# Products with V in fp32, each head and key tile in 32 rows of its own of the accumulation bank, without rests of probabilities and values; steps evicted by ScalarE and VectorE in turn

## The chip, the cores and the metric

The kernel runs on one core of one Trainium2 chip. The metric is the device time of one execution in microseconds (us). Before the change it is 620.19 us, the median of three runs (618.74 to 622.23).

Engines are named as in the profile: PE is TensorE's matmuls, PEld its weight loads, ACT is ScalarE, DVE is VectorE, POOL is GpSimd, SP the queue that issues transfers.

## The reference

One block of a small network on two sequences of 128 tokens with 512 features: cross attention to 2048 context rows, causal self attention over the 128 tokens, and a mixture of eight experts plus a shared one. All is fp32. The change touches the cross attention alone:

```python
N_HEADS, HEAD_DIM = 16, 32                    # x: (2, 128, 512), memory: (2, 2048, 512)
q = _split_heads(x @ wq.T + bq) / np.sqrt(HEAD_DIM)
k = _split_heads(memory @ wk.T + bk)
v = _split_heads(memory @ wv.T + bv)
logit = jnp.einsum('bhqd,bhkd->bhqk', q, k)
logit = jnp.where(m, -jnp.inf, logit)
weights = jax.nn.softmax(logit, axis=-1)
out = jnp.einsum('bhqk,bhkd->bhqd', weights, v)
```

## The kernel before

Every engine has its own program, written out by hand, and semaphores tie them together. The cross attention goes through four stages (two sequences times two halves of the heads, eight heads each). The list that `order(s)` returns sets the order of work of a stage for all engines alike: each engine walks through it and does its part of each entry.

- "K" and "V", eight chunks of 256 context rows each: PE projects keys and values. A chunk's values stand in PSUM; ACT copies them, rounded to fp32r, into the first half of `v_pk` (L964), and DVE subtracts that from the bank and writes the rest into the second half (L1157, `values_out`). So `v_pk` holds, for each key tile of 128 rows and each head, 32 columns of values and 32 columns of rests.
- "S", sixteen units of a head and half of the keys: PE makes scores (L637), DVE takes their maximum (L1117, 1024 wide). "E": ACT takes the exponentials into `prob` (L947). Scores have two places in PSUM.
- "A", 32 steps of two heads and two key tiles: PE transposes four tiles of 128x128 into one of `TB` = 3 banks `TP` (L663). ACT copies the bank, rounded to fp32r, to `pt` (L933), and after it DVE writes what the rounding left (L1192). So each step is evicted twice, first by ACT, then by DVE.
- "O", 32 steps, `LAG` = 3 steps after their "A": PE multiplies with the values (L678, `times_v`). The stationary operand is all of `v_pk` of two heads at one key tile, 128 columns (two heads, each with values and rests); the moving one is 256 columns of `pt` (both heads). A step has four such matmuls (two key tiles, each with rounded probabilities and with their rests). Half of each product, one head's values with the other head's probabilities, is not used. Eight steps (`GSTEPS`) fill the bank `O`; then ACT copies the useful halves to `oraw` in two copies of 64 rows (L921).
- At a stage's end a matmul with `fold` adds the rows of `oraw` that belong to one head (values and rests).

A transpose of step g waits until step g-3 has been evicted (`pt_out`), a product of step g until step g itself has, and an eviction until the place in `pt` (`PB` = 4 steps) has been read (`pv_mm`). `pt` also serves as the place where projected keys wait for their transfer.

The self attention that follows has products of another form, which the prediction reads: `self_transposes` (L766) makes four fp32 transposes of 128x128, and `self_times_v` (L775) makes four fp32 matmuls with 32 stationary and 128 moving columns, whose outputs go to rows `g*32` to `g*32+31` of the bank. All four of one call go to the same 32 rows.

Of the kernel before, what the change touches and what calls it, by code (L numbers as in the profile page):

```python
# [27 lines left out]
ALU = mybir.AluOpType  # L28
# [27 lines left out]

BSTEPS = 4
GSTEPS = 2 * BSTEPS  # L60
GROUPS = STAGE_STEPS // GSTEPS


# [6 lines left out]
LAG = 3  # L70
TB = 3
PTS = 3
PB = 4
KROWS = 3 * HD + 1

E = 8
# [5 lines left out]
def perceiver_kernel(nc, x, ctxT, mask, xwT, xbias, awT, abias, rowbias, gateT,  # L82
# [8 lines left out]
    with ctx:  # L91
        def sb(name, shape, dt=F32, scope=ctx):
            return scope.enter_context(nc.sbuf_tensor(name, shape, dt))
# [4 lines left out]
        def f32(ap):  # L98

            return ap.bitcast(F32)  # L100
# [28 lines left out]
        c_lo = sb("c_lo", [P, CS, IC, CK], F32R, att)  # L129
        qst = sb("qst", [P, OC, HPC, T], F32R, att)  # L130
        kst = sb("kst", [P, OC, HPC, S2], F32R, att)
        v_pk = sb("v_pk", [P, KT, HS, 2, HD], F32R, att)
        pt = sb("pt", [P, 2, 2, PB // 2, BANK], F32R, att)

        nmx = sb("nmx", [P, OC, 2, HPC], F32, att)
        den = sb("den", [P, OC, 2, HPC], F32, att)
# [6 lines left out]

        k_parts = [f32(pt[:, n]) for n in range(2)]

        def pt_part(g, part):

            return pt[:, g % PB // 2, part, g % 2, :]  # L150

        fac_rep = prob[:, 0, 0:2 * UNITS * HD].rearrange("p (a i l d) -> p a i l d", a=PAIRS, i=2, l=2)

# [8 lines left out]
        mask_r = pt[0:B, 1].rearrange("p l k f -> p (l k f)")  # L162
        mask_nan = sb("mask_nan", [B, 2], F32, att)
        att.close()

# [68 lines left out]
        v_mm, v_hi_out, v_out = sem("v_mm"), sem("v_hi_out"), sem("v_out")  # L234
        q_stacked = sem("q_stacked")

        s_mm, nmx_made, exp_done = sem("s_mm"), sem("nmx_made"), sem("exp_done")
        t_mm, pt_hi_out, pt_out, pv_mm, o_out = sem("t_mm"), sem("pt_hi_out"), sem("pt_out"), sem("pv_mm"), sem("o_out")
# [72 lines left out]
        def block_of(g):  # L311
            block = g // BSTEPS
            return block % PAIRS, block // PAIRS, g % BSTEPS

        def home(h):
            return prob[:, h // 2, h % 2 * 2 * BANK:(h % 2 + 1) * 2 * BANK]
# [226 lines left out]
        def _(pe):  # L543
# [106 lines left out]
            def transposes(s, g):  # L650
                p, half, j = block_of(g)
                if j == 0:
                    pe.wait_ge(exp_done, UNITS * s + HS * half + 2 * p + 2)
                if g >= TB:
                    pe.wait_ge(pt_out, s * STAGE_STEPS + g - TB + 1)
                elif g < 2:
                    pe.wait_ge(k_out, s * NCH + NCH - 1 + g)
                else:
                    pe.wait_ge(v_out, (s + 1) * NCH)
                for k in range(2):  # L660
                    for hl in range(2):
                        keys = slice((2 * j + k) * P, (2 * j + k + 1) * P)
                        mm = nc.tensor.transpose(TP[:, g % TB, (2 * k + hl) * P:(2 * k + hl + 1) * P],  # L663
                                                 home(2 * p + hl)[:, keys], ident[:, :])
                mm.then_inc(t_mm, 1)

            def times_v(s, g):
                p, half, j = block_of(g)
                pe.wait_ge(pt_out, s * STAGE_STEPS + g + 1)
                if g == 0:  # L670
                    pe.wait_ge(v_out, (s + 1) * NCH - 1)
                elif g % GSTEPS == 0:
                    pe.wait_ge(o_out, s * GROUPS + g // GSTEPS)
                at = p % 2 * 2 * P
                for k in range(2):
                    kt, pc = half * KT // 2 + 2 * j + k, slice(k * 2 * P, (k + 1) * 2 * P)
                    for part in range(2):
                        mm = nc.tensor.matmul(O[:, at:at + 2 * P],  # L678
                                              v_pk[:, kt, 2 * p:2 * p + 2, :, :].rearrange("p h n d -> p (h n d)"),
                                              pt_part(g, part)[:, pc], start=(j == 0 and k == 0 and part == 0),  # L680
                                              stop=(j == BSTEPS - 1 and k == 1 and part == 1))
                mm.then_inc(pv_mm, 1)

            def broadcast_factors(s):
# [188 lines left out]
        def _(act):  # L873
# [40 lines left out]
            def outputs_out(s, n):  # L914
                act.wait_ge(pv_mm, s * STAGE_STEPS + (n + 1) * GSTEPS)
                if n == 0 and s > 0:
                    act.wait_ge(fold_mm, s)
                p = n % 2 * 2
                for hl in range(2):
                    rows = slice(hl * 2 * HD, (hl + 1) * 2 * HD)  # L920
                    i = nc.scalar.copy(oraw[rows, n // 2, p:p + 2, :],  # L921
                                       O[rows, :].rearrange("p (b l t) -> p b l t", b=2, l=2)[:, :, hl, :])
                i.then_inc(o_out, 1)

            def probabilities_out(s, g):
                act.wait_ge(t_mm, s * STAGE_STEPS + g + 1)
                if g % 2 == 0 and g < PB:

                    for k in range(HPC):
                        act.wait_ge(k_stacked[k][g // 2], KST * 2 * (s + 1))  # L930
# [19 lines left out]
            def stage(s):  # L950
                last = s == STAGES - 1
                for what, n in order(s):
                    if what == "K":
                        if n + CS < NCH:
                            if n >= CS or s == 0:
                                load_c(s, n + CS)
                        elif not last:
                            load_c(s + 1, n + CS - NCH)
                        if n == 1 and not last:
                            load_w(s + 1)  # L960
                    elif what == "V":
                        act.wait_ge(v_mm, s * NCH + n + 1)
                        src = v_bank(n)
                        nc.scalar.copy(v_pk[:, 2 * n:2 * n + 2, :, 0, :],  # L964
                                       src.rearrange("p (k h d) -> p k h d", k=2, h=HS)).then_inc(v_hi_out, 1)
# [90 lines left out]
        def _(dve):  # L1056
# [94 lines left out]
                                                       bias_x[:, 1, oc:oc + 1], part[0][:, o], ALU.add, ALU.subtract)  # L1151
                i.then_inc(k_out, 1)

            def values_out(s, n):
                dve.wait_ge(v_hi_out, s * NCH + n + 1)
                src = v_bank(n)
                nc.vector.tensor_tensor(v_pk[:, 2 * n:2 * n + 2, :, 1, :], src.rearrange("p (k h d) -> p k h d", k=2, h=HS),  # L1157
                                        f32(v_pk[:, 2 * n:2 * n + 2, :, 0, :]), ALU.subtract).then_inc(v_out, 1)

            def normalise(s):  # L1160

# [18 lines left out]
            def stage(s):  # L1180
                for what, n in order(s):
                    if what == "K":
                        keys_out(s, n)
                    elif what == "V":
                        values_out(s, n)
                        if n + CS < NCH and (s > 0 or n > 0):
                            split_c(s, n + CS)
                    elif what == "S":
                        maximum(s, n)
                    elif what == "A":  # L1190
# [208 lines left out]
```

## Time and profile before

| | |
|---|---|
| median of three runs | 620.19 us (618.74 to 622.23) |
| profiled execution | 627.78 us, of it 626.0 us span from the first to the last instruction |
| mean granted TensorE clock | 0.975 |
| PE busy | 587.1 us, 94% of the span |
| DVE busy | 415.1 us, 66% |
| ACT busy | 302.4 us, 48% |

The trace comes from the profiled execution, which is 1.2% above the median. Matmuls are pipelined: one of 256 fp32r columns is recorded as 0.28 us long, while the next starts 0.12 us after it. So gaps between starts tell what PE spends, and a short wait hides behind the recorded end of the matmul before it. An fp32 matmul stands as two weight loads and two matmuls in the trace; an fp32 transpose and an fp32r matmul as one of each.

### The profile page before, as it was taken

To read this page: it belongs to the slowest core of one execution; us is meant where nothing else is said; L and a number is where in the kernel's file an instruction comes from. 1 tells how busy PE (TensorE), PEld (TensorE's weight loads), DVE (VectorE), ACT (ScalarE), POOL (GpSimd) and SP (SyncE) were. 2 spreads that over 40 slices of the span, in tenths; PEclk is the share of its full clock that TensorE was granted. 3 is DMA by queue.
4 is the path that set the end of the run, shared out by engine and by line. 5 is a ranking of instruction groups with operands and counts; after the bars stand their busy time and mean duration, and the time that the engine had idled before them with its cause. 6 is when DMAs were issued, how large, how long until landed. Compare 5 with 4: busy or idle time off the path is not lost.

```text
span 626.0 us, 10660 instructions
## 1 busy us (share of the span) xinstructions
PE 587.1 (94%) x4174; PEld 537.0 (86%) x4174; DVE 415.1 (66%) x614; ACT 302.4 (48%) x540; POOL 84.2 (13%) x90
## 2 busy tenths in 40 slices
PE   3998999999999999999989998799979999999997
PEld 3997988999989999889989886576659899999996
DVE  6546788568787677885766885635366676676652
ACT  3224488214687124884125884334244555555431
POOL 4300730100901004601000002003100000000000
PEclk9997999999999999999989998897979999999999
DMA  7878812297512489320566701932003555454400
GB/s 270 231 206 191 210 41 91 68 233 204 138 68 64 124 216 241 91 86 15 136 147 150 242 0 41 385 135 67 1 12 124 201 179 203 166 193 164 171 1 34
DMA packets 34661, 86.70 MB, mean 139 GB/s; under 512 B 5389, under 2 KB 12557, under 8 KB 30360
## 3 DMA queue, kind: packets, MB, share of 16 engines
q1 hardware_dynamic: 25338, 66.25, 36.0%
q10 hardware_dynamic: 9280, 19.86, 10.3%
q8 instruction: 29, 0.48, 0.3%
q14 instruction: 14, 0.11, 0.1%
HBM read 59.33 MB, written 1.59 MB: 97 GB/s over the span
## 4 chain that ended last, share of the span: by engine, by line
PE 66%; DVE 18%; ACT 6%; DMA 4%; issue 3%; SPq 2%; ACTq 1%; DVEq 0%
PE TP L550 25%; PE O L550 9%; PE S L550 8%; DVE nmx L1117 7%; PE S L556 6%; PE O L678 5%; PE TP L663 5%; DVE pt L1192 4%; ACT pt L933 2%; PE S L637 2%; ACT prob L947 2%; PE TP L556 2%; SPq L383 2%; PE S L753 2%; DVE v_pk L1157 1%
## 5 line engine op out<-in xcount | busy, mean ns | idle before, releaser
L947 ACT ACTIVATE prob<-S,nmx 128x1024 f32<-128x1024 f32 x64 | 71.5, 1117 | 61.5 <-DVE nmx L1117 61.5
L1192 DVE TENSOR_TENSOR pt<-TP,pt 128x512 fp32r<-128x512 f32 x128 | 84.2, 684 | 18.6 <-ACT pt L933 18.4
L550 PE MATMUL TP<-c_hi,w_hi 128*128 128x256 f32 x256 | 76.4, 298 | 10.3 <-DVE c_lo L1080 10.3
L678 PE MATMUL O<-pt,v_pk 128*128 128x256 f32 x512 | 85.2, 295 | 0.7
L663 PE MATMUL TP<-ident,prob 128*128 128x128 f32 x512 | 75.7, 275 | 6.8 <-DVE pt L1192 5.4
L1117 DVE TENSOR_REDUCE nmx<-S 128x1 f32<-128x1024 f32 x64 | 77.7, 1214 | 0.0
L550 PE MATMUL TP<-c_lo,w_hi 128*128 128x256 f32 x256 | 74.9, 293 | 0.0
L550 PE MATMUL TP<-c_hi,w_lo 128*128 128x256 f32 x256 | 74.9, 293 | 0.0
L678 PEld LDWEIGHTS O<-pt,v_pk 128*128 128x128 f32 x512 | 69.6, 190 | 5.8 <-DVE pt L1192 3.1
L933 ACT CAST pt<-TP 128x512 fp32r<-128x512 f32 x128 | 70.1, 591 | 6.2 <-PE TP L663 4.9
L663 PEld LDWEIGHTS TP<-ident,prob 128*128 128x128 f32 x512 | 57.3, 140 | 12.5 <-DVE pt L1192 7.3
L1227 DVE TENSOR_TENSOR e_lo<-eraw,e_hi 128x2048 fp32r<-128x2048 f32 x27 | 61.7, 2285 | 3.7 <-ACT e_hi L1003 3.7
L550 PE MATMUL TP<-x_hi,e_hi 128*128 128x256 f32 x216 | 61.8, 286 | 1.4 <-DVE x_lo L1285 1.4
L550 PEld LDWEIGHTS TP<-c_hi,w_hi 128*128 128x128 f32 x256 | 51.8, 202 | 12.1 <-issue 9.7
L550 PE MATMUL TP<-x_lo,e_hi 128*128 128x256 f32 x216 | 61.5, 285 | 0.0
L550 PE MATMUL TP<-x_hi,e_lo 128*128 128x256 f32 x216 | 61.5, 284 | 0.0
L1003 ACT CAST e_hi<-eraw 128x2048 fp32r<-128x2048 f32 x27 | 51.4, 1908 | 9.4 <-DMA eraw<-w 4.8
L550 PEld LDWEIGHTS TP<-c_lo,w_hi 128*128 128x128 f32 x256 | 51.6, 202 | 0.5
L550 PEld LDWEIGHTS TP<-c_hi,w_lo 128*128 128x128 f32 x256 | 51.6, 202 | 0.0
L637 PE MATMUL S<-kst,qst 97*128 97x512 f32 x128 | 43.8, 423 | 6.1 <-DMA kst<-mask_row 4.1
L550 PEld LDWEIGHTS TP<-x_hi,e_hi 128*128 128x128 f32 x216 | 41.7, 193 | 2.1 <-issue 1.8
L550 PEld LDWEIGHTS TP<-x_lo,e_hi 128*128 128x128 f32 x216 | 41.7, 193 | 0.3
(163 smaller groups left out, 1236.3 us busy)
## 6 DMA issues: line engine op xcount, KB each, us to landing
eraw<-w SPq DMA_DIRECT2D x27, 1024.0 KB, 4.8
kst<-pt SPq DMA_DIRECT2D x192, 128.0 KB, 3.3
craw<-ctxT ACTq DMA_DIRECT2D x29, 512.0 KB, 3.7
wraw<-xwT ACTq DMA_DIRECT2D x8, 512.0 KB, 5.3
craw<-ctxT SPq DMA_DIRECT2D x3, 512.0 KB, 8.1
qst<-q_parts SPq DMA_DIRECT2D x18, 64.0 KB
prob<-xwT SPq DMA_DIRECT2D x1, 1024.0 KB, 9.0
q_parts<-prob SPq DMA_DIRECT2D x2, 512.0 KB, 4.3
```

Source lines behind the costliest of these rows:

```text
L383: sp.dma_start(f32(kst[at:at + HD, :, g, (n - 1) * CK:(n + 1) * CK]), k_parts[n // 2 % 2][rows, part]).then_inc(k_stacked[g][n // 2 % 2], 16)
L550: mm = nc.tensor.matmul(out_ap, l, r, start=(ic == 0 and n == 0), stop=(ic == IC - 1 and n == 2))
L556: mm = nc.tensor.matmul(out_ap, a(ic), b(ic), start=(ic == 0), stop=(ic == IC - 1))
L637: mm = nc.tensor.matmul(S[:, 2 * (u % 2) + n, :], qst[0:KROWS, h // HPC, h % HPC, :], kst[0:KROWS, h // HPC, h % HPC, keys], start=True, s ...
L663: mm = nc.tensor.transpose(TP[:, g % TB, (2 * k + hl) * P:(2 * k + hl + 1) * P], home(2 * p + hl)[:, keys], ident[:, :])
L678: mm = nc.tensor.matmul(O[:, at:at + 2 * P], v_pk[:, kt, 2 * p:2 * p + 2, :, :].rearrange("p h n d -> p (h n d)"), pt_part(g, part)[:, pc] ...
L933: nc.scalar.copy(pt_part(g, 0), TP[:, g % TB, :]).then_inc(pt_hi_out, 1)
L947: nc.scalar.activation(home(h), S[:, 2 * (u % 2):2 * (u % 2) + 2, :].rearrange("p n k -> p (n k)"), ACT.Exp, bias=nmx[one], accum_out=den[ ...
L1003: nc.scalar.copy(e_hi(slot)[:, k], eraw[:, k]).then_inc(e_hi_made, 1)
L1117: nc.vector.tensor_reduce(nmx[:, h // HPC, half, h % HPC:h % HPC + 1], S[:, 2 * (u % 2):2 * (u % 2) + 2, :].rearrange("p n k -> p (n k)"), ...
L1192: nc.vector.tensor_tensor(pt_part(n, 1), TP[:, n % TB, :], f32(pt_part(n, 0)), ALU.subtract).then_inc(pt_out, 1)
L1227: nc.vector.tensor_tensor(e_lo(slot)[:, k], eraw[:, k], f32(e_hi(slot)[:, k]), ALU.subtract).then_inc(e_made, 1)
```

## The change

`v` holds the values once, in fp32, and `pt` the transposed probabilities once, in fp32; there are no rests. A step of "O" has four fp32 matmuls of 32 stationary columns (one head's values at one key tile) and 128 moving columns. Each of the four (two heads, two key tiles) writes 32 rows of its own of the bank `O`, and the two key tiles of a head are added later by `fold`, as values and rests were. All four pairs of heads fit the bank side by side, so it is filled in 16 steps and copied to `oraw` in one copy of 128 rows. A step is evicted once: even steps by ACT, odd ones by DVE. `pt` has 8 places.

```diff
-GSTEPS = 2 * BSTEPS
+GSTEPS = PAIRS * BSTEPS
-PB = 4
+PB = 8
-        v_pk = sb("v_pk", [P, KT, HS, 2, HD], F32R, att)
-        pt = sb("pt", [P, 2, 2, PB // 2, BANK], F32R, att)
+        v = sb("v", [P, KT, HS, HD], F32, att)
+        pt = sb("pt", [P, 2, PB // 2, BANK], F32, att)
+        def wait_pt(eng, s, g):
+            eng.wait_ge(pt_out[g % 2], (s * STAGE_STEPS + g) // 2 + 1)
...
             def times_v(s, g):
                 p, half, j = block_of(g)
-                pe.wait_ge(pt_out, s * STAGE_STEPS + g + 1)
+                wait_pt(pe, s, g)
...
-                at = p % 2 * 2 * P
                 for k in range(2):
-                    kt, pc = half * KT // 2 + 2 * j + k, slice(k * 2 * P, (k + 1) * 2 * P)
-                    for part in range(2):
-                        mm = nc.tensor.matmul(O[:, at:at + 2 * P],
-                                              v_pk[:, kt, 2 * p:2 * p + 2, :, :].rearrange("p h n d -> p (h n d)"),
-                                              pt_part(g, part)[:, pc], start=(j == 0 and k == 0 and part == 0),
-                                              stop=(j == BSTEPS - 1 and k == 1 and part == 1))
+                    kt = half * KT // 2 + 2 * j + k
+                    for hl in range(2):
+                        rows, at = slice((2 * hl + k) * HD, (2 * hl + k + 1) * HD), (2 * k + hl) * P
+                        mm = nc.tensor.matmul(O[rows, p * T:(p + 1) * T], v[:, kt, 2 * p + hl, :], pt_of(g)[:, at:at + P],
+                                              start=(j == 0), stop=(j == BSTEPS - 1))
                 mm.then_inc(pv_mm, 1)
...
-                p = n % 2 * 2
-                for hl in range(2):
-                    rows = slice(hl * 2 * HD, (hl + 1) * 2 * HD)
-                    i = nc.scalar.copy(oraw[rows, n // 2, p:p + 2, :],
-                                       O[rows, :].rearrange("p (b l t) -> p b l t", b=2, l=2)[:, :, hl, :])
-                i.then_inc(o_out, 1)
+                nc.scalar.copy(oraw[:, n, :, :].rearrange("p a t -> p (a t)"), O[:, :]).then_inc(o_out, 1)
...
-                nc.scalar.copy(pt_part(g, 0), TP[:, g % TB, :]).then_inc(pt_hi_out, 1)
+                nc.scalar.copy(pt_of(g), TP[:, g % TB, :]).then_inc(pt_out[0], 1)
...
-            def values_out(s, n):
-                dve.wait_ge(v_hi_out, s * NCH + n + 1)
...
+            def probabilities_out(s, g):
+                dve.wait_ge(t_mm, s * STAGE_STEPS + g + 1)
...
+                nc.vector.tensor_copy(pt_of(g), TP[:, g % TB, :]).then_inc(pt_out[1], 1)
...
-                    elif what == "A":
-                        dve.wait_ge(pt_hi_out, s * STAGE_STEPS + n + 1)
-                        nc.vector.tensor_tensor(pt_part(n, 1), TP[:, n % TB, :], f32(pt_part(n, 0)),
-                                                ALU.subtract).then_inc(pt_out, 1)
+                    elif what == "A" and n % 2:
+                        probabilities_out(s, n)
```

On PE, in the middle of the first stage's steps (transposes L663, scores L637, products L678), before:

```order
L678 MATMUL O<-pt,v_pk 128x256 x8
L663 MATMUL TP<-ident,prob 128x128 x8
L637 MATMUL S<-kst,qst 128x512 x2
L678 MATMUL O<-pt,v_pk 128x256 x4
L663 MATMUL TP<-ident,prob 128x128 x4
L678 MATMUL O<-pt,v_pk 128x256 x4
```

At the same place after it (L669 are the transposes, L643 the scores, L684 the products):

```order
L684 MATMUL O<-pt,v 32x128 x4
L669 MATMUL TP<-ident,prob 128x128 x4
L684 MATMUL O<-pt,v 32x128 x4
L669 MATMUL TP<-ident,prob 128x128 x4
L643 MATMUL S<-kst,qst 128x512 x2
L684 MATMUL O<-pt,v 32x128 x4
```

The products keep their number and become narrow ones; the two steps that stood together where the bank was full after eight steps are taken apart, since it is now full after sixteen. From its first to its last run of products a stage has 27 runs of L684 and 26 runs of L669 between them: 24 of the latter are of four transposes, one of eight, one of sixteen; of the products one run is of eight matmuls in the middle, one of eight at the start, one of sixteen at the end, and 24 are of four. Eight pairs of scores lie in it.

On DVE, where the steps of the first stage begin (maxima L1117, rests of values L1157, rests of probabilities L1192, keys L1150), before:

```order
L1150 SCALAR_TENSOR_TENSOR pt<-TP,bias_x,pt 128x256 x2
L1117 TENSOR_REDUCE nmx<-S 128x1
L1157 TENSOR_TENSOR v_pk<-TP,v_pk 128x16x32
L1117 TENSOR_REDUCE nmx<-S 128x1
L1157 TENSOR_TENSOR v_pk<-O,v_pk 128x16x32
L1192 TENSOR_TENSOR pt<-TP,pt 128x512 x2
L1117 TENSOR_REDUCE nmx<-S 128x1
L1157 TENSOR_TENSOR v_pk<-TP,v_pk 128x16x32
L1117 TENSOR_REDUCE nmx<-S 128x1
L1192 TENSOR_TENSOR pt<-TP,pt 128x512 x2
```

The same stretch after it (keys L1149, maxima L1116, copies of probabilities L1160):

```order
L1149 SCALAR_TENSOR_TENSOR pt<-TP,bias_x,pt 128x256 x2
L1116 TENSOR_REDUCE nmx<-S 128x1 x2
L1160 COPY pt<-TP 128x512
L1116 TENSOR_REDUCE nmx<-S 128x1 x2
L1160 COPY pt<-TP 128x512
```

The rests of values are gone, and of the steps every second one remains, as a copy.

## Rows read from the trace of the kernel before

**Rows 1.** The page: the span and PE's share of it.
```profile
span 626.0 us, 10660 instructions
PE 587.1 (94%) x4174; PEld 537.0 (86%) x4174; DVE 415.1 (66%) x614; ACT 302.4 (48%) x540; POOL 84.2 (13%) x90
```

**Rows 2.** Busy time by stretch; PEclk is the granted clock.
```profile
core 0: us, PE busy (x) PEld busy (x) DVE busy (x) ACT busy (x) POOL busy (x), PEclk, DMA share, GB/s
77.07:112.93 35.86, 33.96 (x264) 31.34 (x263) 30.66 (x43) 29.76 (x58) 9.58 (x11) 1.00 0.19 58
113.20:164.00 50.80, 50.51 (x407) 49.43 (x406) 33.41 (x54) 16.84 (x28) 8.87 (x6) 1.00 0.74 189
```

**Rows 3.** Timeline of PE, first stage: first and last products. Start, length, engine, line.
```profile
77.07 1.11 PE L678 MATMUL O<-pt,v_pk 128*128 128x256 f32 x8
...
110.82 2.39 PE L678 MATMUL O<-pt,v_pk 128*128 128x256 f32 x16
```

**Rows 4.** Timeline of PE near the end of the same stage.
```profile
107.70 0.60 PE L663 MATMUL TP<-ident,prob 128*128 128x128 f32 x4
108.06 0.73 PE L678 MATMUL O<-pt,v_pk 128*128 128x256 f32 x4
108.62 0.60 PE L663 MATMUL TP<-ident,prob 128*128 128x128 f32 x4
```

**Rows 5.** Timeline of PE in the same stage, a pair of scores between.
```profile
83.83 0.60 PE L663 MATMUL TP<-ident,prob 128*128 128x128 f32 x4
84.18 0.71 PE L637 MATMUL S<-kst,qst 97*128 97x512 f32 x2
84.73 0.64 PE L678 MATMUL O<-pt,v_pk 128*128 128x256 f32 x4
85.20 0.60 PE L663 MATMUL TP<-ident,prob 128*128 128x128 f32 x4
```

**Rows 6.** Waits from 77.07 to 112.93: who waited for whom, us, times, longest.
```profile
DVE pt L1192 <- ACT pt L933: 4.6, 10, 0.9
```

**Rows 7.** Self attention: timeline of PE, and the durations of line 775 (min/median/max).
```profile
442.20 0.66 PE L766 MATMUL TP<-ident,sc_s 128*128 128x128 f32 x4
442.79 1.06 PE L775 MATMUL TP<-pt_s,v_s 128*32 128x128 f32 x8
443.78 0.66 PE L766 MATMUL TP<-ident,sc_s 128*128 128x128 f32 x4
...
L775 PE MATMUL TP<-pt_s,v_s x32: 272/273/297, 435.4 to 443.6; 128*32 128x128 f32 x32
```

**Rows 8.** Two calls of line 775 in a row: timeline of PE, PEld, DVE.
```profile
452.58 1.53 PE L775 MATMUL O<-pt_s,v_s 128*32 128x128 f32 x16
...
452.58 0.14 PEld L775 LDWEIGHTS O<-pt_s,v_s 128*32 128x32 f32 x2 [0.76 <-issue]
...
453.04 0.14 PEld L775 LDWEIGHTS O<-pt_s,v_s 128*32 128x32 f32 x3
...
454.14 0.69 DVE L1262 COPY a2T<-O 128x512 f32<-128x512 f32 x1 [4.20 <-PE O L775]
```

**Rows 9.** Groups of instructions on ACT and DVE: busy time, mean ns of one.
```profile
L947 ACT ACTIVATE prob<-S,nmx 128x1024 f32<-128x1024 f32 x64 | 71.5, 1117 | 61.5 <-DVE nmx L1117 61.5
L933 ACT CAST pt<-TP 128x512 fp32r<-128x512 f32 x128 | 70.1, 591 | 6.2 <-PE TP L663 4.9
...
L1117 DVE TENSOR_REDUCE nmx<-S 128x1 f32<-128x1024 f32 x64 | 77.7, 1214 | 0.0
...
L1258 DVE COPY pt_s<-TP 128x512 f32<-128x512 f32 x8 | 5.4, 677 | 2.7 <-PE TP L766 2.6
```

**Rows 10.** Busy time by stretch, self attention; PEclk before the last two numbers.
```profile
418.50:424.00 5.50, 5.50 (x32) 3.85 (x31) 3.48 (x4) 3.94 (x17) 0.00 (x0) 0.99 0.00 0
424.00:430.70 6.70, 6.70 (x14) 3.53 (x14) 2.23 (x5) 3.03 (x18) 2.04 (x2) 0.50 0.48 157
433.00:450.00 17.00, 15.51 (x112) 12.01 (x111) 8.62 (x18) 7.30 (x33) 5.97 (x6) 1.00 0.00 1
```

More of the change, by code:

```diff
@@ L142, in perceiver_kernel, with pt_of @@
         prob = sb("prob", [P, 4, S2], F32, att)
-        k_parts = [f32(pt[:, n]) for n in range(2)]
-        def pt_part(g, part):
-            return pt[:, g % PB // 2, part, g % 2, :]
+        k_parts = [pt[:, n].rearrange("p (l o) f -> p l o f", l=2) for n in range(2)]
+        def pt_of(g):
+            return pt[:, g % PB // (PB // 2), g % (PB // 2), :]
         fac_rep = prob[:, 0, 0:2 * UNITS * HD].rearrange("p (a i l d) -> p a i l d", a=PAIRS, i=2, l=2)
@@ L161, in perceiver_kernel @@
         mask_u = aT[0:B, :, :].rearrange("p c t -> p (c t)").bitcast(U8)[:, 0:S2]
-        mask_r = pt[0:B, 1].rearrange("p l k f -> p (l k f)")
+        mask_r = pt[0:B, 1].rearrange("p k f -> p (k f)").bitcast(F32R)
         mask_nan = sb("mask_nan", [B, 2], F32, att)
@@ L233, in perceiver_kernel @@
         k_stacked = [[sem(f"k_stacked_{g}_{n}") for n in range(2)] for g in range(HPC)]
-        v_mm, v_hi_out, v_out = sem("v_mm"), sem("v_hi_out"), sem("v_out")
+        v_mm, v_out = sem("v_mm"), sem("v_out")
         q_stacked = sem("q_stacked")
         s_mm, nmx_made, exp_done = sem("s_mm"), sem("nmx_made"), sem("exp_done")
-        t_mm, pt_hi_out, pt_out, pv_mm, o_out = sem("t_mm"), sem("pt_hi_out"), sem("pt_out"), sem("pv_mm"), sem("o_out")
+        t_mm, pv_mm, o_out = sem("t_mm"), sem("pv_mm"), sem("o_out")
+        pt_out = [sem("pt_out_act"), sem("pt_out_dve")]
         fac_step, fac_exp, fac_made, rb_mm = sem("fac_step"), sem("fac_exp"), sem("fac_made"), sem("rb_mm")
@@ L654, in transposes @@
                 if g >= TB:
-                    pe.wait_ge(pt_out, s * STAGE_STEPS + g - TB + 1)
+                    wait_pt(pe, s, g - TB)
                 elif g < 2:
@@ L917, in outputs_out @@
                     act.wait_ge(fold_mm, s)
-                p = n % 2 * 2
-                for hl in range(2):
-                    rows = slice(hl * 2 * HD, (hl + 1) * 2 * HD)
-                    i = nc.scalar.copy(oraw[rows, n // 2, p:p + 2, :],
-                                       O[rows, :].rearrange("p (b l t) -> p b l t", b=2, l=2)[:, :, hl, :])
-                i.then_inc(o_out, 1)
+                nc.scalar.copy(oraw[:, n, :, :].rearrange("p a t -> p (a t)"), O[:, :]).then_inc(o_out, 1)
             def probabilities_out(s, g):
                 act.wait_ge(t_mm, s * STAGE_STEPS + g + 1)
-                if g % 2 == 0 and g < PB:
+                if g in (0, PB // 2):
                     for k in range(HPC):
-                        act.wait_ge(k_stacked[k][g // 2], KST * 2 * (s + 1))
+                        act.wait_ge(k_stacked[k][g // (PB // 2)], KST * 2 * (s + 1))
                 if g >= PB:
                     act.wait_ge(pv_mm, s * STAGE_STEPS + g - PB + 1)
-                nc.scalar.copy(pt_part(g, 0), TP[:, g % TB, :]).then_inc(pt_hi_out, 1)
+                nc.scalar.copy(pt_of(g), TP[:, g % TB, :]).then_inc(pt_out[0], 1)
             def exps(s, u):
@@ L963, in stage @@
                         src = v_bank(n)
-                        nc.scalar.copy(v_pk[:, 2 * n:2 * n + 2, :, 0, :],
-                                       src.rearrange("p (k h d) -> p k h d", k=2, h=HS)).then_inc(v_hi_out, 1)
+                        nc.scalar.copy(v[:, 2 * n:2 * n + 2, :, :],
+                                       src.rearrange("p (k h d) -> p k h d", k=2, h=HS)).then_inc(v_out, 1)
                         if n + CS < NCH:
@@ L969, in stage @@
                         exps(s, n)
-                    elif what == "A":
+                    elif what == "A" and n % 2 == 0:
                         probabilities_out(s, n)
@@ L1152, in keys_out @@
                 i.then_inc(k_out, 1)
-            def values_out(s, n):
-                dve.wait_ge(v_hi_out, s * NCH + n + 1)
-                src = v_bank(n)
-                nc.vector.tensor_tensor(v_pk[:, 2 * n:2 * n + 2, :, 1, :], src.rearrange("p (k h d) -> p k h d", k=2, h=HS),
-                                        f32(v_pk[:, 2 * n:2 * n + 2, :, 0, :]), ALU.subtract).then_inc(v_out, 1)
+            def probabilities_out(s, g):
+                dve.wait_ge(t_mm, s * STAGE_STEPS + g + 1)
+                if g in (1, PB // 2 + 1):
+                    for k in range(HPC):
+                        dve.wait_ge(k_stacked[k][g // (PB // 2)], KST * 2 * (s + 1))
+                if g >= PB:
+                    dve.wait_ge(pv_mm, s * STAGE_STEPS + g - PB + 1)
+                nc.vector.tensor_copy(pt_of(g), TP[:, g % TB, :]).then_inc(pt_out[1], 1)
             def normalise(s):
@@ L1184, in stage @@
                     elif what == "V":
-                        values_out(s, n)
                         if n + CS < NCH and (s > 0 or n > 0):
@@ L1189, in stage @@
                         maximum(s, n)
-                    elif what == "A":
-                        dve.wait_ge(pt_hi_out, s * STAGE_STEPS + n + 1)
-                        nc.vector.tensor_tensor(pt_part(n, 1), TP[:, n % TB, :], f32(pt_part(n, 0)),
-                                                ALU.subtract).then_inc(pt_out, 1)
+                    elif what == "A" and n % 2:
+                        probabilities_out(s, n)
                     elif what == "F":
```

## The prediction

> **What bounds the kernel now.** I read the page first: PE is busy for 587 of 626 us [rows 1], so what PE has to issue, and what it waits for, is the time. Then busy time by stretch, cut where the change acts. From a stage's first product to its last is 35.86 us in the first stage [rows 2]: the start at 77.07 is the first row of [rows 3], and the end is 110.82 + 2.39 - 0.28, the start of the last product [rows 3]. There are four such stretches, all between 35.85 and 35.86 us long. In the projections between them PE is busy for 50.51 of 50.80 us [rows 2], although DVE makes the rests of values there: an eviction saved there has nothing to give.
>
> Inside a stretch, where nothing waits, a step is 0.92 us: transposes start at 107.70, products at 108.06, the next transposes at 108.62 [rows 4], so 0.36 for transposes and 0.56 for products. A pair of scores adds 0.45: transposes to scores 0.35, scores to products 0.55, products 0.47 (85.20 - 84.73), less 0.92 [rows 5]. Between first and last product lie 30 runs of transposes, 32 of products less the last matmul (0.12) and eight pairs of scores: 30 x 0.36 + 32 x 0.56 - 0.12 + 8 x 0.45 = 32.2 us of issue. The other 3.6 us are waits. They hide in part behind recorded ends (PE shows 35.86 - 33.96 = 1.9 idle, [rows 2]). Behind them stands the double eviction: DVE waits 4.6 us for ACT's copy of the same bank [rows 6], both engines have exponentials (1.12) or maxima (1.21) to do between copies [rows 9], and PE may be only three steps ahead.
>
> **What the change adds on PE.** Four fp32 matmuls of 32 columns are in the trace: line 775. There, without a wait, transposes start at 442.20, products at 442.79, transposes again at 443.78 [rows 7]: 1.58 us a step, not 0.92. I take it apart. One matmul is recorded 0.273 long, so eight of them run from first to last start in 1.06 - 0.27 = 0.79, that is 0.13 to the second and 0.11 to each later one. The four transposes take 0.66 - 0.27 = 0.39 to the last start. What is left is 442.79 - 442.20 - 0.39 = 0.20 on the way into the narrow products and 443.78 - 442.79 - 0.79 = 0.20 on the way out. Before, those changes cost nothing beside the matmuls themselves. They come twice per run of products.
>
> But the four of line 775 share 32 rows and must follow one another; the changed kernel's four go to four different groups of rows. What two groups do to each other is in the trace once. Two calls of line 775 for neighbouring groups stand in a row, sixteen matmuls, and they take 1.53 - 0.27 = 1.26 us from first to last start [rows 8], where 15 x 0.11 would be 1.65. At 453.04 three weight loads start within 0.03 us, where before it there was one per 0.11: the second group began while the first had three matmuls to go (the last start is 452.58 + 1.26 = 453.84, and 7 x 0.11 before it is 453.07). DVE's copy of the bank at 454.14 waited for the last of them, so the overlap is real and not only recorded. Both groups then ran at 0.11 each. So groups run side by side, and a group may hold several matmuls that have not begun.
>
> Call x the time from the first to the last start of the four products. If all four groups start at once, x is one gap between the first and second matmul of a group, 0.13. If nothing overlaps, it is 0.79. Two loads of the same group stand 0.03 apart [rows 8]; if each further group starts 0.03 after the one before, x = 0.13 + 3 x 0.03 = 0.22. I take that, since the row of two groups is nearest.
>
> The Trainium skill ("TensorE: Matmul & The Clock Gate", Part 3, Measured speedup vs the span model) puts about 4 ns between tiles that run side by side; as an estimate from that page x would be 0.14, each stage 27 x 0.08 = 2.2 us shorter than my sum, and the time 600. No row here has four groups at once.
>
> **The sum for one stretch.** From the order: 27 runs of products, 26 runs of transposes between them, eight pairs of scores.
> - Transposes: 24 x 0.39, one run of eight (0.39 + 4 x 0.11 = 0.83), one of sixteen (0.39 + 12 x 0.11 = 1.71): 11.9.
> - Ways in and out: 26 x 0.40 = 10.4, and 0.2 for the first in and last out.
> - Scores: 8 x 0.45 = 3.6.
> - Products: 27x, and 0.87 for the steps that stand together (a step behind another adds two matmuls per group, 0.22; four such outside the first of their runs in the end's run of four and one in the middle's give 0.65 + 0.22): 6.8 at x = 0.22.
>
> Together 32.9, against 32.2 of issue now. So PE gets no less to do; the gain is the waits.
>
> **What the change takes away.** An eviction is now one copy. ACT has 16 of 0.59, eight exponentials of 1.12 and two copies of the bank; DVE 16 of 0.68 (the copy of line 1258, same shape and bank) and eight maxima of 1.21 [rows 9]: ACT about 20 and DVE about 21 of 33 us, where DVE has 30.66 of 35.86 today [rows 2]. A bank that comes free behind a maximum is copied 1.21 + 0.68 = 1.9 us after its transposes; PE needs it three steps later, about 3 x 1.0 us. So of the 3.6 us of waits I leave 0.2. If half of them stayed, that would cost 1.6 per stage. Rests of values: eight subtractions on DVE per stage, hidden by PE today, taken at nothing; the most there is to gain is PE's 0.3 us per stage [rows 2]. The new copy of the bank O follows every sixteenth step, behind it stand one run of transposes, scores and another run (1.2 us), and it is a copy of 0.6: nothing.
>
> Per stage 35.86 - 33.1 = 2.75, four stages 11. The profiled execution (627.8 us, 626.0 of it span, 1.2% above the median) would come to 617, the median of 620.2 to **609 us**.
>
> **The rivals.** A change of 0.5%, 3.1 us, is what a measurement of this kernel can tell.
> - *Two groups at a time, not four* (slower). The trace shows two groups together and never four; four moving streams at once may be more than the operands' path carries. Then x is 0.13 + 2 x 0.11 = 0.35, and 27 x 0.13 = 3.5 us per stage go back: 623. The sign turns at x = 0.22 + 2.75/27 = 0.32. For it: no row with four. Against: nothing in the row of two shows either being slowed. 10%.
> - *Strictly one after the other in start* (slower). If a matmul may not start before the one ahead of it, the second of a group holds up the next group, and the groups make a staircase: x = 0.13 + 3 x 0.11 = 0.46, 27 x 0.24 = 6.5 more per stage, 635 us. Against: in [rows 8] the second group starts with three of the first still to come. The Trainium skill's same page (Part 3, The mechanism) says that matmuls start and end strictly in program order; by that rule this case holds, and the trace's two groups do not agree. 7%.
> - *No overlap at all* (the change doesn't do what it would): x = 0.79, 27 x 0.57 = 15.4 more per stage, 671 us. The row of two speaks against it. 4%.
> - *The waits stay.* A copy by turns queues behind exponentials and maxima on either engine, so PE may still wait for the one that is late. Half of today's 3.6 us left gives 609 + 4 x 1.6 = 615; nearly all, with x at 0.25, gives 620. 9% for the half and more.
> - *The clock falls.* PE's matmuls become narrow. In the self attention the clock stood at 0.99 from 418.5 to 424 with matmuls of 32 rows, and the next stretch had 0.50, 1.2 GHz instead of 2.4 [rows 10]; but from 433 to 450, where the very mix of four transposes and four narrow products runs, it was 1.00 [rows 10]. If it fell in all four stretches, the transposes, scores and products of 22 us would double: 4 x 22 more, near 700. 3%.
>
> **How the numbers follow.** My forecast, four groups side by side and the waits gone, gets 67%. Its own range is x from 0.13 without any wait (32.9 - 27 x 0.09 = 30.5, 21 us gained, 599) to x = 0.30 (617). With the waits that stay (9%) and two groups (10%) the range is 600 to 630: what lies below 600, the staircase, no overlap and the clock are left out, under 20%. Faster by over 0.5% (under 617): 67% and a third of the waits' case, less the edge, 0.68. Within: the rest of the waits' case, part of the two groups, 0.11. Slower: 0.21.
>
> **What would show it.** The 27 runs of products: eight recorded matmuls with first to last start near 0.2, against 0.35, 0.46 or 0.79. Transposes to transposes near 1.0 us where no scores stand between, with 0.2 on either side of the products. From first to last product 33 us, PE waiting for copies for less than 1 us, DVE's busy time in the stretch near 21 us, granted clock 1.00. The projections between unchanged at 50.8. It is wrong if x is over 0.32, or if the ways in and out cost more than 0.4 together: 0.1 more there is 2.6 us a stage, 10 us in all.

## Result: 605.1 us, 2.9% faster, and the profile after

The changed kernel takes 605.11 us in the median of four runs (602.05 to 606.45), beside 621.21 us (618.74 to 624.12, four runs) for the kernel before on the same chip. The ratio is 0.971, with a 95% interval of 0.968 to 0.975: 15.6 to 19.9 us gained. The forecast was 609 us, in a range of 600 to 630.

The profiled execution took 606.45 us, of it 604.7 us span. The page of the changed kernel, as in [rows 1]:

```profile
span 604.7 us, 11492 instructions
PE 576.2 (95%) x4686; PEld 490.1 (81%) x4686; DVE 357.8 (59%) x518; ACT 263.8 (44%) x452; POOL 84.2 (14%) x90
```

PE is busy for a larger share of a shorter span, and DVE has lost 57 us of work. Where the time went shows in busy time by stretch (start:end, length, then busy time and count of each engine, granted clock, share and rate of the transfers). The cuts are the first stage from its first product to the start of its last, the projections after it, and the projections ahead of the last stage:

```profile
75.88:107.32 31.44, 31.44 (x392) 20.19 (x392) 20.82 (x26) 20.59 (x38) 9.49 (x11) 1.00 0.21 66
107.60:160.30 52.70, 52.54 (x420) 51.31 (x420) 30.82 (x49) 16.91 (x27) 10.20 (x6) 1.00 0.72 187
276.90:329.90 53.00, 52.71 (x424) 51.34 (x420) 30.82 (x49) 17.10 (x27) 0.00 (x0) 1.00 0.60 137
```

The first row answers to the first of [rows 2]: 31.44 us instead of 35.86, without a gap on PE, where there were 1.9 us. DVE and ACT are busy for 21 us each instead of 30, and the clock is 1.00. In the other three stages the stretch is 31.44 us as well, so the four stretches give 4 x 4.41 = 17.6 us, inside the interval. The projections, cut in the kernel before from the same product to the same one (not as in [rows 2], which is cut shorter):

```profile
113.20:165.60 52.40, 52.11 (x420) 51.03 (x419) 35.01 (x57) 17.44 (x28) 10.21 (x6) 1.00 0.74 189
290.90:346.40 55.50, 53.56 (x419) 52.51 (x419) 35.09 (x57) 17.44 (x28) 0.00 (x0) 0.97 0.58 130
```

After the first stage they are unchanged, 52.40 and 52.70. Ahead of the last one this execution of the kernel before needed 2.5 us more, at a clock of 0.97 and with more idle time. That is a good part of what the two profiled spans differ by beyond the stretches (21.3 against 17.6 us), and that execution was 1.2% above its median: the medians differ by 16.1.

The timeline of PE in the first stage of the changed kernel, the start of the stretch, some steps of its middle and the last run of products (start, length, engine, line), as in [rows 3 to 5]:

```profile
75.88 0.65 PE L684 MATMUL O<-pt,v 128*32 128x128 f32 x16
76.46 1.09 PE L669 MATMUL TP<-ident,prob 128*128 128x128 f32 x8
...
95.49 0.43 PE L684 MATMUL O<-pt,v 128*32 128x128 f32 x8
95.84 0.65 PE L669 MATMUL TP<-ident,prob 128*128 128x128 f32 x4
96.25 0.71 PE L643 MATMUL S<-kst,qst 97*128 97x512 f32 x2
96.89 0.42 PE L684 MATMUL O<-pt,v 128*32 128x128 f32 x8
97.25 0.66 PE L669 MATMUL TP<-ident,prob 128*128 128x128 f32 x4
97.84 0.42 PE L684 MATMUL O<-pt,v 128*32 128x128 f32 x8
98.19 0.66 PE L669 MATMUL TP<-ident,prob 128*128 128x128 f32 x4
...
106.32 1.28 PE L684 MATMUL O<-pt,v 128*32 128x128 f32 x32
```

A step is 98.19 - 97.25 = 0.94 us, where [rows 4] gave 0.92. So PE's own work has hardly become less. Eight recorded matmuls of 0.27 each lie between 97.84 and 98.26: from the first start to the last are 0.42 - 0.27 = 0.15 us, the x of the prediction. The last transpose starts at 97.25 + 0.66 - 0.27 = 97.64, 0.20 before the first product; from the last product's start (97.84 + 0.15) to the next transpose at 98.19 are 0.20 again. How the four begin shows in the same timeline cut at 97.87, with the weight loads:

```profile
97.83 0.14 PEld L684 LDWEIGHTS O<-pt,v 128*32 128x32 f32 x5 [0.17 <-issue]
97.84 0.32 PE L684 MATMUL O<-pt,v 128*32 128x128 f32 x4
```

Four matmuls start within 0.03 us. Two of the same group of rows are 0.11 apart or more ([rows 7]), so these are one of each group, and the second of the first group starts behind them.

The waits of the stretch (who waited for whom, us, times, longest). DVE's wait for ACT [rows 6] is gone, PE shows no wait for a copy, and both copying engines wait for transposes:

```profile
ACT pt L932 <- PE TP L669: 8.1, 11, 1.3
DVE pt L1160 <- PE TP L669: 7.9, 10, 1.2
```

### The profile page after: what moved, and what is told of

Its sections match the earlier page's. It is cut to its first block, busy times and chain, and to the rows that moved or that the text cites. A ratio compares the mean times of both kernels' runs of the same rounds, so it can differ in the third digit from the quotient of the medians.

```text
span 604.7 us, 11492 instructions
## 1 busy us (share of the span) xinstructions
PE 576.2 (95%) x4686; PEld 490.1 (81%) x4686; DVE 357.8 (59%) x518; ACT 263.8 (44%) x452; POOL 84.2 (14%) x90
## 3 DMA queue, kind: packets, MB, share of 16 engines
q10 hardware_dynamic: 9280, 19.86, 10.4%
## 4 chain that ended last, share of the span: by engine, by line
PE 85%; DVE 5%; DMA 3%; issue 2%; SPq 2%; ACT 2%; ACTq 1%; DVEq 0%
PE TP L556 29%; PE TP L669 12%; PE O L556 10%; PE S L556 8%; PE O L684 7%; PE S L562 6%; PE S L643 4%; PE TP L562 2%; SPq L389 2%; PE S L757 2%; DMA wraw<-xwT 1%; ACTq L347 1%; DMA kst<-pt 1%; DMA kst<-mask_row 1%; ACT c_hi L903 1%
## 5 line engine op out<-in xcount | busy, mean ns | idle before, releaser
L1116 DVE TENSOR_REDUCE nmx<-S 128x1 f32<-128x1024 f32 x64 | 78.0, 1218 | 18.2 <-PE S L643 18.2
L556 PE MATMUL TP<-c_hi,w_hi 128*128 128x256 f32 x256 | 76.0, 297 | 10.4 <-DVE c_lo L1079 10.4
L669 PE MATMUL TP<-ident,prob 128*128 128x128 f32 x512 | 80.6, 284 | 0.0
L669 PEld LDWEIGHTS TP<-ident,prob 128*128 128x128 f32 x512 | 54.6, 140 | 21.7 <-issue 17.5
L1160 DVE COPY pt<-TP 128x512 f32<-128x512 f32 x64 | 44.0, 688 | 41.8 <-PE TP L669 41.8
L556 PEld LDWEIGHTS TP<-c_hi,w_hi 128*128 128x128 f32 x256 | 50.8, 198 | 12.9 <-issue 10.4
L1079 DVE TENSOR_TENSOR c_lo<-craw,c_hi 128x1024 fp32r<-128x1024 f32 x20 | 24.5, 1225 | 54.3 <-ACT c_hi L903 54.3
L932 ACT COPY pt<-TP 128x512 f32<-128x512 f32 x64 | 37.5, 586 | 32.2 <-PE TP L669 32.2
L684 PE MATMUL O<-pt,v 128*32 128x128 f32 x1024 | 51.2, 283 | 0.0
L643 PE MATMUL S<-kst,qst 97*128 97x512 f32 x128 | 44.0, 425 | 3.0 <-DMA kst<-mask_row 2.9
```

The lines of the kernel that those rows point to most:

```text
L556: mm = nc.tensor.matmul(out_ap, l, r, start=(ic == 0 and n == 0), stop=(ic == IC - 1 and n == 2))
L643: mm = nc.tensor.matmul(S[:, 2 * (u % 2) + n, :], qst[0:KROWS, h // HPC, h % HPC, :], kst[0:KROWS, h // HPC, h % HPC, keys], start=True, s ...
L684: mm = nc.tensor.matmul(O[rows, p * T:(p + 1) * T], v[:, kt, 2 * p + hl, :], pt_of(g)[:, at:at + P], start=(j == 0), stop=(j == BSTEPS - 1))
L932: nc.scalar.copy(pt_of(g), TP[:, g % TB, :]).then_inc(pt_out[0], 1)
L1079: nc.vector.tensor_tensor(c_lo[:, n], craw[:, n], f32(c_hi[:, n]), ALU.subtract).then_inc(c_made[c], 1)
L1116: nc.vector.tensor_reduce(nmx[:, h // HPC, half, h % HPC:h % HPC + 1], S[:, 2 * (u % 2):2 * (u % 2) + 2, :].rearrange("p n k -> p (n k)"), ...
```

## Experiments

Eight kernels ran, four beside runs of the kernel before with a median of 622.15 us (seven runs), four beside 621.77 us (ten runs). The diffs are against the changed kernel, and a stretch is, as above, from the first product to the start of the last in the first stage.

**One and two groups of rows.** Theory: the narrow products pay only because four groups run side by side. Rival: they are cheap by themselves, and the groups add little. The first kernel sends all four products of a step to the same 32 rows.

```diff
-rows, at = slice((2 * hl + k) * HD, (2 * hl + k + 1) * HD), ...
-start=(j == 0), stop=(j == BSTEPS - 1)
+rows, at = slice(p * HD, (p + 1) * HD), ...
+start=(j == 0 and k + hl == 0), stop=(j == BSTEPS - 1 and k + hl == 2)
```

> The changed kernel, but all four products of a step write the same 32 rows of the bank (which rows depends on the pair of heads), so its output is not the reference's: heads and key tiles are added up in one place. Nothing else differs. Theory A (the four products run at the same time because they go to different groups of rows): they now follow one another at 0.11 us, a stretch from first to last product grows from 31.4 us to 31.4 + (256 - 27) x 0.109 + 27 x 0.024 - 5.2 = 51.9 us, four stretches 82 us more, about 687 us. Rival B (groups do not matter, narrow matmuls are short in themselves): 31.4 us and 605 us as in the changed kernel.

The second sends them to two groups, two products each.

```diff
-rows, at = slice((2 * hl + k) * HD, (2 * hl + k + 1) * HD), ...
-start=(j == 0), stop=(j == BSTEPS - 1)
+rows, at = slice(2 * hl * HD, (2 * hl + 1) * HD), ...
+start=(j == 0 and k == 0), stop=(j == BSTEPS - 1 and k == 1)
```

> The changed kernel, but the two key tiles of a head share 32 rows, so two groups of rows are used instead of four; the rows between are left as they were, so the output is not the reference's. Theory A (each group runs by itself at 0.11 us a matmul, groups side by side): first to last start of a step's products 0.13 + 2 x 0.11 + 0.01 = 0.36 instead of 0.15, a stretch 31.4 + 6.6 = 38.1 us, 632 us in all. Rival (only two groups ever run together, also in the changed kernel): no difference, 605 us.

Measured: one group 687.3 us (a single run), two groups 630.23 us (627.3 to 631.9), ratio 1.014 (1.009 to 1.019). A run of products and the stretch, with one group:

```profile
101.06 1.06 PE L684 MATMUL O<-pt,v 128*32 128x128 f32 x8
102.05 0.66 PE L669 MATMUL TP<-ident,prob 128*128 128x128 f32 x4
```

```profile
77.13:128.81 51.68, 51.68 (x392) 40.70 (x392) 21.11 (x26) 20.67 (x38) 9.46 (x11) 1.00 0.14 41
```

With two groups:

```profile
100.91 0.63 PE L684 MATMUL O<-pt,v 128*32 128x128 f32 x8
101.47 0.66 PE L669 MATMUL TP<-ident,prob 128*128 128x128 f32 x4
```

```profile
75.04:112.89 37.85, 37.85 (x392) 26.88 (x392) 20.88 (x26) 20.66 (x38) 9.46 (x11) 1.00 0.18 55
```

The same matmuls, the same copies: x is 1.06 - 0.27 = 0.79, 0.63 - 0.27 = 0.36 and 0.15 for one, two and four groups, and the stretch is 51.68, 37.85 and 31.44 us, with PE busy throughout. The way out is 102.05 - 101.06 - 0.79 = 0.20 and 101.47 - 100.91 - 0.36 = 0.20, as with four. With two groups the kernel is slower than before: four at once decide the sign. In these two kernels products of one group also add into the same columns of the bank; that is not what spaces them, as line 775's four write to different columns of the same 32 rows and are 0.11 apart too ([rows 7]).

**The old products with one eviction.** Theory: most of the gain is the eviction, not the products. Rival: the products of 32 rows are what gains. This kernel keeps the products and rests of values of the kernel before, but copies each step once, by turns, into eight places; both products read the same rounded copy, so the rests of probabilities are left out of the result.

```diff
-GSTEPS = PAIRS * BSTEPS
+GSTEPS = 2 * BSTEPS
...
+for part in range(2):
+    mm = nc.tensor.matmul(O[:, at:at + 2 * P], v_pk[:, kt, 2 * p:2 * p + 2, :, :]...,
+                          pt_of(g)[:, pc], ...)
```

> The products of the kernel before (fp32r, values and rests side by side, four matmuls of 256 columns, the bank full after eight steps), the rests of values as before, but each step evicted once, by ACT and DVE in turn, with eight places; both halves of a product read the same copy, so the rests of probabilities are left out and the rounded ones counted twice: the output is not the reference's. Theory W (the gain is the waits of the double eviction): PE's issue of 32.2 us per stretch stays, the 3.6 us of waits go to 0.2 or less: stretch 32.3, 14 us gained, 607 us. Rival N (the gain is in the narrow products): stretch 35.8, 621 us as before.

Measured: 608.94 us (606.97 to 611.41), ratio 0.979 (0.974 to 0.984). Its stretch:

```profile
75.37:107.86 32.49, 32.44 (x265) 31.24 (x264) 21.58 (x28) 22.14 (x43) 9.59 (x11) 1.00 0.20 64
```

Of the 4.41 us a stretch, 35.85 - 32.49 = 3.4 come with the single eviction; the rest of the change, the new products and the missing rests of values above all, adds 1.05. This kernel has eight places in `pt` as well, where the kernel before has four. The two were not run apart, but in the stretch of the kernel before ACT's copies wait for transposes alone, and none shows a wait for a product, that is for a place:

```profile
ACT pt L933 <- PE TP L663: 1.2, 4, 0.3
```

The stretch is close to the 32.2 us of issue that the prediction had counted for the old order.

**Two evictions with the new products.** The other half of the same question: ACT copies every step, DVE then subtracts into a place that no one reads, and PE waits for DVE.

```diff
+p_rest = sb("p_rest", [P, PB, BANK], F32, att)
-eng.wait_ge(pt_out[g % 2], (s * STAGE_STEPS + g) // 2 + 1)
+eng.wait_ge(pt_out[1], s * STAGE_STEPS + g + 1)
...
-nc.vector.tensor_copy(pt_of(g), TP[:, g % TB, :]).then_inc(pt_out[1], 1)
+dve.wait_ge(pt_out[0], s * STAGE_STEPS + g + 1)
+nc.vector.tensor_tensor(p_rest[:, g % PB, :], TP[:, g % TB, :], pt_of(g), ALU.subtract).then_inc(pt_out[1], 1)
```

> The changed kernel with its narrow fp32 products, but every step is evicted twice as before: ACT copies the bank, then DVE subtracts the copy from the bank into a tile that nobody reads, and PE waits for DVE. The output is the reference's. Theory W: waits come back, up to 3.6 us per stretch: stretch 33 to 35 us, 611 to 619 us. Rival N (narrow products are the gain): stretch 31.4, 605 us.

Measured: 615.94 us (614.49 to 617.33), ratio 0.989 (0.985 to 0.993). Its stretch:

```profile
76.66:110.75 34.09, 32.04 (x393) 20.11 (x392) 29.42 (x41) 28.04 (x53) 9.50 (x11) 1.00 0.20 61
```

and a row of its waits over the whole run:

```profile
PE TP L670 <- DVE p_rest L1156: 5.3, 12, 0.6
```

PE is idle for 34.09 - 32.04 = 2.05 us of the stretch, and waits stand at transposes behind DVE (at products too, 2.1 us over the whole run). 34.09 - 31.44 = 2.65 us return with the second eviction, less than the 3.4 that went with it under the old products: the two halves do not add up exactly, as a wait depends on what PE has to do meanwhile.

**The rests of values back.** Their eight subtractions had been taken at nothing. This kernel is the changed one with them, into a place that no one reads, PE waiting for them.

```diff
+v_rest = sb("v_rest", [P, KT, HS, HD], F32, att)
...
+nc.vector.tensor_tensor(v_rest[:, 2 * n:2 * n + 2, :, :], src..., v[:, 2 * n:2 * n + 2, :, :],
+                        ALU.subtract).then_inc(v_out, 1)
```

> The changed kernel with the rests of values made again by DVE as before (eight subtractions of 0.69 us per stage, into a tile that nobody reads, and PE waits for them). The output is the reference's. Theory W: they lie beside the projections, where PE had 0.3 us idle per stage with them; no difference that can be told, 605 to 607 us. Rival: their 22 us of DVE, and the wait behind them, were part of the gain: 608 us or more.

Measured: 605.99 us (603.66 to 608.37, six runs), ratio 0.976 (0.972 to 0.979), within what can be told from the changed kernel's 0.971. The trace tells more. Stretch and timeline of PE:

```profile
73.61:105.48 31.87, 31.51 (x392) 20.19 (x392) 21.48 (x28) 20.65 (x38) 9.49 (x11) 1.00 0.21 65
```

```profile
74.62 1.09 PE L670 MATMUL TP<-ident,prob 128*128 128x128 f32 x8 [0.36 <-DVE v_rest L1166]
```

The stretch's first eight transposes wait 0.36 us for the last rests, which they do not in the changed kernel (76.46 above), and the stretch is 0.43 us longer. So the rests of values cost some 0.4 us a stage, 1.7 in all, at a place inside the stretch and not in the projections.

**Fewer runs of products.** Theory: the ways in and out are what the new products now cost, so half as many runs, of eight products each, save a way in and a way out for each run saved. Rival: the copies can't follow two steps at a time. Here the order has transposes of two steps, then products of two steps, with `LAG` 5.

```diff
-LAG = 3
+LAG = 5
...
-products = [("O", g - LAG)] if g - LAG > 1 else []
+products = [("O", g - LAG), ("O", g - LAG + 1)] if g % 2 and g - LAG > 1 else []
```

> The changed kernel with the steps in pairs: transposes of two steps, then products of two steps that were evicted before them (LAG 5), so PE goes into and out of the narrow products half as often. The output is the reference's. If each way in and out costs 0.20 us as read: two steps take 0.82 + 0.20 + 0.37 + 0.20 = 1.59 instead of 1.88 us, 12 to 13 pairs per stretch, 31.4 - 3.6 = 27.8 us, 591 us in all. Rival (three banks for transposes are too few for pairs: the second of a pair needs the bank of two steps before, which may stand behind a maximum or an exponential): a wait of 0.3 to 0.5 us in eight or more pairs gives 3 to 4 us back, stretch 31 us, 603 to 606 us.

Measured: 589.97 us (587.57 to 591.12), ratio 0.950 (0.946 to 0.953), the best of all. A pair of steps, and the stretch:

```profile
97.81 0.64 PE L683 MATMUL O<-pt,v 128*32 128x128 f32 x16
98.39 1.09 PE L668 MATMUL TP<-ident,prob 128*128 128x128 f32 x8
99.41 0.64 PE L683 MATMUL O<-pt,v 128*32 128x128 f32 x16
...
101.01 1.52 PE L683 MATMUL O<-pt,v 128*32 128x128 f32 x48
```

```profile
74.74:102.25 27.51, 27.51 (x392) 21.48 (x392) 20.73 (x26) 20.20 (x38) 9.49 (x11) 1.00 0.24 76
```

Two steps take 99.41 - 97.81 = 1.60 us, instead of 2 x 0.94. Sixteen recorded matmuls need 0.64 - 0.27 = 0.37 from first to last start (2 x 0.15 when apart), eight transposes 1.09 - 0.27 = 0.82 (2 x 0.39): 0.11 more, against 0.40 for a way in and out. The stretch is 3.93 us shorter than the changed kernel's with the same 392 matmuls, and PE has no gap: this is issue that was saved, and the rival's wait for copies did not come. In the last run six steps stand together, and each further one adds 0.22: 0.15 + 5 x 0.22 = 1.25 = 1.52 - 0.27. The same order with `LAG` 3 (the diff is against the kernel just shown):

```diff
-LAG = 5
+LAG = 3
```

> As pairs, but the products follow two steps closer (LAG 3: after the transposes of steps g-1 and g come the products of g-3 and g-2). If the banks alone limit, as with pairs; if the products have to wait for evictions too, slower than pairs by 0.3 us in some pairs, 1 to 3 us per stretch. 591 to 603 us.

Measured: 592.16 us (591.12 to 593.74), ratio 0.952 (0.948 to 0.956), not to be told from the one before. In the trace the stretch is 27.99 us, with PE fully busy. Its last run of products is shorter (four steps, not six), so there is one run more, which by the figures above costs 0.40 - 0.11 = 0.29 of the 0.48 us. The other 0.2 lies inside that last run:

```profile
102.91 1.28 PE L683 MATMUL O<-pt,v 128*32 128x128 f32 x32
```

From first to last start it takes 1.28 - 0.27 = 1.01, where four steps without a wait take 0.15 + 3 x 0.22 = 0.81: a wait that PE's busy time hides. The changed kernel has the same one (see "The waits" below).

Then, with the paired steps and `LAG` 5, the scores at even steps and each exponential two steps behind, so that they don't stand between a pair's transposes and its products:

```diff
-SCORES_AT = {3: 8, 6: 9, 8: 10, 11: 11, 13: 12, 16: 13, 18: 14, 21: 15}
+SCORES_AT = {2: 8, 6: 9, 8: 10, 10: 11, 12: 12, 16: 13, 18: 14, 20: 15}
```

> As pairs, with scores only at even steps, so that they stand between the two transposes of a pair and give the bank of the second 0.43 us more to come free; exponentials two steps after the scores. If pairs waits for banks: 0.5 to 1.5 us per stretch faster than pairs. If it does not: the same as pairs within 2 us.

Measured: 594.52 us (591.43 to 594.89), ratio 0.955 (0.951 to 0.959): 4.5 us slower than without the move, so neither of the two expectations held. Its stretch, and PE at the start of it:

```profile
74.82:103.56 28.74, 27.99 (x392) 21.66 (x392) 20.73 (x26) 20.33 (x38) 9.46 (x11) 1.00 0.24 72
```

```profile
75.39 0.66 PE L668 MATMUL TP<-ident,prob 128*128 128x128 f32 x4
76.20 0.73 PE L642 MATMUL S<-kst,qst 97*128 97x512 f32 x2 [0.15 <-ACT prob L945]
76.77 1.47 PE L668 MATMUL TP<-ident,prob 128*128 128x128 f32 x12
78.84 0.65 PE L668 MATMUL TP<-ident,prob 128*128 128x128 f32 x4 [0.60 <-DVE pt L1159]
```

The scores, now at step 2 instead of 3, start 76.20 - (75.39 + 0.66 - 0.27) = 0.42 us after the last transpose before them, where 0.03 is usual (96.25 in the changed kernel), and wait for an exponential. The transposes at 78.84 start 0.87 us after the one before them (76.77 + 1.47 - 0.27 = 77.97), where 0.11 is usual, and wait for DVE's copy. Together that is 0.39 + 0.76 = 1.15 of the 1.23 us by which the stretch is longer; PE shows 0.75 of it as idle, the rest hides behind recorded ends. No pair behind that waits for a bank, here or without the move, so the move had nothing to gain.

## Why the prediction was right, and where its sizes were off

**The bound.** PE's issue and its waits set the time, in the four stretches alone: confirmed. The stretches give 17.6 us, and the projections between are unchanged where the clock was the same.

**"So PE gets no less to do; the gain is the waits."** Nearly so. The old order's issue was 32.2 us, and with one eviction it ran in 32.49; the new one takes 31.44. Of the 4.41 us, 3.4 go with the second eviction, some 0.4 with the rests of values, and what is left, about 0.6, is PE having less to do (a rough figure, as the three come from kernels that differ in more than one thing). The prediction had PE with 0.7 more to do.

**Four groups side by side.** Confirmed, by the change and by taking groups away. The rivals *two groups* (x 0.35, 623 us) and *no overlap* (x 0.79, 671 us) were run as kernels: x came out at 0.36 and 0.79, the times at 630 and 687. Those are above the rivals' figures because their stretches (37.85 and 51.68) are longer than the sums gave: 33.1 + 3.5 = 36.6, and 33.1 + 15.4 = 48.5. The prediction's sum has four steps that stand behind another, at 0.22 each, and the rivals' sums kept that. In the order there are five: one in the first run, one in the middle, three in the last. With two groups each adds 0.44, with one 0.87, which makes 36.6 + 5 x 0.44 - 0.87 = 37.9 and 48.5 + 5 x 0.87 - 0.87 = 52.0.

**The size of x.** This is the term that was off most: 0.22 forecast, 0.153 measured (of the run at 95.49, the first matmul starts at 95.486 and the last at 95.639), 27 x 0.067 = 1.8 us a stretch. It was made of 0.13 to the second matmul of a group and 0.03 for each further group. The 0.03 came from two weight loads of the same group; between groups the starts lie much closer, in the same run at 95.486, 95.493, 95.499 and 95.506, so 0.007 each. The Trainium skill ("TensorE: Matmul & The Clock Gate", Part 3, Measured speedup vs the span model) has about 4 ns there, which gave an x of 0.14: the trace shows 7 ns and 0.15, far nearer to it than to the prediction's 0.03.

**The staircase did not come.** Four groups start within 0.03 us, and the first group's second matmul after them. In the program, a step's four products follow group by group, and each is two matmuls in the trace. The records do not name the group, but two matmuls of one group are never closer than 0.11 here, so the second of the first group starts behind the first of the fourth. In [rows 8] the second call's first load stands likewise ahead of three matmuls of the first call. The Trainium skill ("TensorE: Matmul & The Clock Gate", Part 3, The mechanism) says that matmuls start strictly in program order; the trace does not agree with that for groups of rows.

**Ways in and out.** 0.20 and 0.20 were forecast from line 775 and measured again with one, two and four groups. They are 26 x 0.40 = 10.4 us of a stretch of 31.4, and eat up most of what the products gain: added up from the starts, the runs of products are 5.4 us of a stretch here and 13.8 in the kernel with the old products and one eviction, and of the difference 7.3 us go back into the ways and the transposes between. That fewer runs are worth 3.9 us a stretch shows the term again, from the other side. The Trainium skill ("TensorEngine Tiling (Array Packing)", Tiling Modes, Key Properties) says that TensorE drains when the tiling mode changes, and that tiles of one mode run independently; both fit these rows, though what PE does in the 0.20 us was not seen.

**The waits.** Forecast 0.2, and 0.2 is left, though PE is busy for 31.44 of 31.44 us. From step to step there is none. But the last run of products (106.32 above) takes 1.28 - 0.27 = 1.01 from first to last start instead of the 0.81 of four steps without a wait. Its last step waits for DVE's copy; this hides behind recorded ends of PE and shows in the weight loads alone:

```profile
107.17 0.16 PEld L684 LDWEIGHTS O<-pt,v 128*32 128x32 f32 x8 [0.26 <-DVE pt L1160]
```

So the rival of waits that stay fell. The copies were forecast at 0.59 and 0.68; the groups of the changed kernel (busy time, mean ns of one) have 0.586 and 0.688:

```profile
L1160 DVE COPY pt<-TP 128x512 f32<-128x512 f32 x64 | 44.0, 688 | 41.8 <-PE TP L669 41.8
L932 ACT COPY pt<-TP 128x512 f32<-128x512 f32 x64 | 37.5, 586 | 32.2 <-PE TP L669 32.2
```

**The rests of values.** Taken at nothing, with PE's idle time in the projections as the most to gain. They cost 0.4 us a stage at the first transposes inside the stretch: the cover was looked for in the wrong place. The timeline of the kernel before had this wait at the same place:

```profile
78.47 1.09 PE L663 MATMUL TP<-ident,prob 128*128 128x128 f32 x8 [0.29 <-DVE v_pk L1157]
```

**The sum.** 33.1 us were forecast, 31.44 measured. Added up from the starts in the timeline, transposes and scores are 15.5 (forecast 11.9 + 3.6), the ways 10.55 (10.4, and 0.2 for a first way in and a last way out that lie outside the stretch), the wait 0.2 (0.2) and the products 5.2 (6.8). So the products alone are off: 1.8 less by x, 0.22 more by the fifth step that was not counted. That this step and the ways outside nearly cancel in the sum is luck. With 31.44 in place of 33.1 the forecast of 609 becomes 620.2 - 17.6 = 602.6, inside the spread of the runs, though below their median.

**The clock** stayed at 1.00 in the stretch, so that rival fell.

## What to carry to other kernels

Narrow products in four groups of rows run nearly for the price of one, but each change between full and narrow matmuls has a price of its own (here 0.40 us there and back): count the changes first, and put several steps into each run. Before crediting such a change to the new instruction, run the old instruction with the new eviction; here that alone gave three quarters of the gain. Where a copy of a bank goes through two engines one after the other, the wait hides behind recorded ends on PE, and only a count of starts against the length of the stretch shows it.

## What the runs showed of the hardware

An fp32 matmul of 32 stationary and 128 moving columns occupies its group of rows for 0.11 us per recorded matmul (0.13 for the first of a run), two of them to a product, whether one, two or four groups are at work: 0.79, 0.36 and 0.15 us for the same four products. A second group does not slow the first, and neither do a third and a fourth: with paired steps, four matmuls in each of four groups take 0.37 us, as in two groups they take 0.36. The change between transposes of 128 columns and products of 32 takes 0.20 us each way, in the kernels with one, two and four groups and with paired steps alike, at a granted clock of 1.00, which is 2.4 GHz. With transposes and narrow products in alternation for 31 us, the clock did not fall.
